# Projection of an inverted-bottleneck block: the fourth row tile beside the other three in TensorE's fourth column tile

## What was changed

Each half image has four row tiles. Before, each of the four was projected alone in three of the four column tiles. Now there are three groups per half: row tiles 0, 1 and 2 go as before in partitions 0 to 95 of a bank, and beside each of them the fourth column tile (partitions 96 to 127) computes 32 output channels of row tile 3. So row tile 3 is finished, 32 channels at a time, with the third group. `x1` has six steps in place of eight, with two additions each: one of 96 partitions for the tile of its own and one of 32 partitions, which moves its result from partitions 96 to 127 to those of the channels. The identity of the split tile is loaded to partitions 96 to 127 of `xc_0`, and the bias is copied there in the setup. The tables of the order are new for all engines.

```diff
+NPR = 2 * (NTH - 1)
 TIMES = {
     "PE": {
-        ... "proj": (17715, 17813, 17969, 18168, 18268, 18519, 18523, 18570),
-        "center 0": (17916, 18221, 18291, 18493, 18836, 18931, 19136, 19491),
+        ... "proj": (17724, 17872, 17979, 17998, 18120, 18153),
+        "center 0": (17944, 18265, 18277, 18339, 18380, 18522, 18696, 18861),
...
     "DVE": {
-        "x1": (17957, 18116, 18310, 18328, 18458, 18625, 18753, 19009), "rstd 0": (19545,),
+        "x1": (18335, 18383, 18462, 18673, 18745, 19096), "rstd 0": (19837,),
...
     "POOL": {
-        "norm_a": (7380, 7563, 10331, 12320, 12554, 12760, 13721, 14241), "gn 0": (24932,), "root 0": (25640,),
-        "root 1": (28036,),
+        "norm_a": (2245, 2298, 3298, 4019, 4530, 5386, 5455, 10126), "gn 0": (20768,), "root 0": (21305,),
+        "root 1": (23562,),
...
-    XC0 = sb("xc_0", [C, NPOS], fp32)
+    XC0FULL = sb("xc_0", [128, NPOS], fp32)
+    XC0 = XC0FULL[0:C, :]
+    SSPLIT = XC0FULL[C:128, :]
...
     def load_s(sp, a, t):
-        sp.wait_ge(sem["layer0_done"], at(NT * a + t - 1 if t >= 2 else 0))
-        sp.dma_start(RA[t % 2][:, :], s_dram[a, :, t * TW:(t + 1) * TW]).then_inc(s_loaded[t % 2], 16)
+        h, r = divmod(t, NTH)
+        if r == 1:
+            u = NTH * h + NTH - 1
+            sp.wait_ge(sem["layer0_done"], at(NPR * (a - 1) + (NTH - 1) * (h + 1)))
+            sp.dma_start(SSPLIT[:, NQ * h * TW:NQ * (h + 1) * TW].rearrange("p (m n) -> p m n", m=NQ),
+                         s_dram[a, :, u * TW:(u + 1) * TW].rearrange("(m p) n -> p m n", m=NQ)).then_inc(s_split[h], 16)
+        else:
+            k = (NTH - 1) * h + max(r - 1, 0)
+            u = NTH * h + max(r - 1, 0)
+            sp.wait_ge(sem["layer0_done"], at(NPR * a + k - 1 if k >= 2 else 0))
+            sp.dma_start(RA[k % 2][:, :], s_dram[a, :, u * TW:(u + 1) * TW]).then_inc(s_loaded[k % 2], 16)
...
             elif name == "proj":
-                t = arg[0]
-                if t == 0:
+                h, r = divmod(arg[0], NTH - 1)
+                if arg[0] == 0:
                     pe.wait_ge(sem["se_vector"], at(3 * (a + 1)))
                 wait_bank(pe, prev)
-                o = ring[bank][0:C, 0:TW]
-                for k in range(NCH):
-                    columns(o, WPS[:, k, :], tile(conv(k, t // NTH), t % NTH, 128), start=(k == 0), stop=False)
-                columns(o, WPS[:, NCH + t // NTH, :], tile(ACC4, t % NTH, 128), start=False, stop=True)\
-                    .then_inc(sem["projected"], 1)
+                for k in range(NCH + 1):
+                    weights = WPS[:, k if k < NCH else NCH + h, :]
+                    maps = conv(k, h) if k < NCH else ACC4
+                    start, stop = k == 0, k == NCH
+                    columns(ring[bank][0:C, 0:TW], weights, tile(maps, r, 128), start=start, stop=stop)
+                    last = mm(ring[bank][C:C + QUAD, 0:TW], weights[:, QUAD * r:QUAD * r + QUAD],
+                              tile(maps, NTH - 1, 128), start=start, stop=stop)
+                last.then_inc(sem["projected"], 1)
...
             elif name == "x1":
-                t = arg[0]
+                h, r = divmod(arg[0], NTH - 1)
+                k = arg[0]
+                t, u = NTH * h + r, NTH * h + NTH - 1
                 dve.wait_ge(stored[t], at(16 * (a - 1)))
-                dve.wait_ge(s_loaded[t % 2], at(16 * (NT // 2 * a + t // 2 + 1)))
-                dve.wait_ge(sem["projected"], at(NT * a + t + 1))
-                v.scalar_tensor_tensor(out=tile(XA, t), in0=ring[bank][0:C, 0:TW], scalar=B3[:, :],
-                                       in1=RA[t % 2][:, :], op0=ALU.add, op1=ALU.add)\
+                dve.wait_ge(s_loaded[k % 2], at(16 * (NPR // 2 * a + k // 2 + 1)))
+                dve.wait_ge(sem["projected"], at(NPR * a + k + 1))
+                v.scalar_tensor_tensor(out=tile(XA, t), in0=ring[bank][0:C, 0:TW], scalar=B3[0:C, 0:1],
+                                       in1=RA[k % 2][:, :], op0=ALU.add, op1=ALU.add)
+                dve.wait_ge(stored[u], at(16 * (a - 1)))
+                dve.wait_ge(s_split[h], at(16 * (a + 1)))
+                v.scalar_tensor_tensor(out=XA[QUAD * r:QUAD * r + QUAD, u * TW:(u + 1) * TW],
+                                       in0=ring[bank][C:128, 0:TW], scalar=B3[C:128, r:r + 1],
+                                       in1=SSPLIT[:, (NQ * h + r) * TW:(NQ * h + r + 1) * TW], op0=ALU.add, op1=ALU.add)\
                     .then_inc(sem["layer0_done"], 1)
```

More of the change, by code:

```diff
@@ L52 @@
     "SP": {
[L53 to L63, removed]
+        "load_x": (-1564, -893, 1317, 2167, 3551, 3617, 3925, 4007),
@@ new lines @@
+        "reload_x": (4008, 4732, 5046, 5217, 6369, 7387, 7923, 8812), "rstd_a": (5047,),
+        "fetch_a": (5476, 5516, 5549, 5718, 5755, 5769, 6070, 6389),
+        "save_s": (5847, 7173, 7258, 7601, 8387, 9009, 10492, 10644), "texp 0": (6941, 7020, 7362, 7709),
+        "texp 1": (10336, 10341, 10394, 10497), "texp 2": (11160, 11336, 12015, 12266),
+        "texp 3": (13821, 14122, 14170, 14540), "fetch_s": (17704, 17794, 17875, 18190, 19771, 19979, 19988, 19997),
+        "rstd 0": (20064,), "fetch 0": (20235, 20277, 20327, 20332, 20342, 20645, 21111, 21126), "rstd 1": (22651,),
@@ L64 @@
+        "fetch 1": (22668, 22679, 22801, 22949, 23113, 23401, 23418, 23627),
+        "shift": (24307, 24412, 24863, 24890, 25436, 25505, 25668, 25740), "rstd 2": (31132,),
+        "fetch 2": (31147, 31251, 31286, 31870, 33638, 33820, 33856, 33971),
+        "store": (34009, 36611, 36966, 37481, 37700, 37990, 38325, 39124),
     },
     "PE": {
-        "center_a": (3365, 3519, 3547, 3717, 3985, 4146, 4428, 4899),
-        "var_a": (3664, 3740, 3944, 4172, 4372, 4776, 4942, 5204), "expand 0": (6684, 6859, 7357, 7671, 8149),
[13 rows of a table removed]
@@ L81 @@
-        "combo": (25049, 25250, 25338, 25449, 25630, 25658, 26191, 26548),
[6 rows of a table removed]
+        "center_a": (3466, 3575, 3867, 4035, 4303, 4675, 4868, 5475),
+        "var_a": (3868, 4065, 4181, 4394, 4693, 5097, 5498, 5634), "expand 0": (6989, 7101, 7265, 7340, 7637),
[13 rows of a table added]
+        "combo": (25092, 25596, 25941, 26038, 26318, 26358, 26612, 26928),
[6 rows of a table added]
     },
     "ACT": {
-        "center_a": (3574, 3594, 3727, 3797, 4157, 4237, 4645, 5071), "expand 0": (6944, 7123, 7678, 7892, 8288),
[12 rows of a table removed]
-        "combo": (25122, 25371, 25453, 25755, 25861, 26118, 26231, 26798),
@@ L104 @@
-        "fold": (25169, 25760, 25828, 26114, 26148, 26460, 26929, 26980),
[4 rows of a table removed]
+        "center_a": (3892, 4083, 4235, 4352, 4679, 5278, 5343, 5422), "expand 0": (7246, 7598, 7756, 8227, 8285),
[12 rows of a table added]
+        "combo": (25404, 25572, 25812, 26104, 26326, 26601, 26964, 27229),
+        "fold": (25770, 25833, 26182, 26730, 26957, 27074, 27161, 27457),
[4 rows of a table added]
     },
     "DVE": {
-        "rstd_a": (5379,), "norm_a": (5750, 5783, 6037, 6665, 6805, 7192, 7448, 7467),
[13 rows of a table removed]
-        "gn_var 1": (27054,), "gn_affine 1": (27225,), "gn_weights": (27268,),
[4 rows of a table removed]
+        "rstd_a": (5168,), "norm_a": (5622, 5814, 5991, 6773, 6831, 7212, 7671, 7960),
[13 rows of a table added]
@@ L130 @@
+        "gn_var 1": (27487,), "gn_affine 1": (27751,), "gn_weights": (27774,),
[4 rows of a table added]
     },
     "POOL": {
-        "norm_a": (7380, 7563, 10331, 12320, 12554, 12760, 13721, 14241), "gn 0": (24932,), "root 0": (25640,),
-        "root 1": (28036,),
+        "norm_a": (2245, 2298, 3298, 4019, 4530, 5386, 5455, 10126), "gn 0": (20768,), "root 0": (21305,),
+        "root 1": (23562,),
     },
@@ L247, in program @@
     BN3 = sb("bn3", [C, 4], fp32)
-    B3 = sb("bn3_bias", [C, 1], fp32)
+    B3 = sb("bn3_bias", [128, NQ], fp32)
     TWZ = sb("w_toeplitz", [128, NGR * 3 * 2, 32], fp32)
@@ L289, in program @@
     s_stored = [nc.alloc_semaphore(f"s_stored{n}") for n in range(XSLOTS)]
+    s_split = [nc.alloc_semaphore(f"s_split{n}") for n in range(2)]
     s_loaded = [nc.alloc_semaphore(f"s_loaded{n}") for n in range(2)]
@@ L314, in program, with summed @@
     fetch_of = {fetch: n for n, fetch in enumerate(fetches)}
+    def summed(image, t):
+        h, r = divmod(t, NTH)
+        return NPR * image + (NTH - 1) * h + min(r, NTH - 2) + 1
     def tile(buf, t, p=C):
@@ L413, in wait_bank @@
         elif name == "proj":
-            pe.wait_ge(sem["layer0_done"], at(NT * i + a[0] + 1))
+            pe.wait_ge(sem["layer0_done"], at(NPR * i + a[0] + 1))
     def vector_newton(y, v, tmp, s, base):
@@ L485, in sync_steps @@
                 rstd_out("a", "a", "a", n + 1)
-                sp.wait_ge(sem["layer0_done"], at(NT * a))
+                sp.wait_ge(sem["layer0_done"], at(NPR * a))
             elif name == "fetch_a":
@@ L547, in sync_steps @@
                 t = arg[0]
-                sp.wait_ge(s_stored[t % XSLOTS], at(16 * (NT // XSLOTS * a + t // XSLOTS + 1)))
```

(14 more changed lines are left out.)

## What the kernel has to compute

```python
B, CIN, H, W = (32, 96, 56, 56)
MID, SEH, COUT, K = (576, 24, 96, 3)

def _L0_conv_ref(x, ...):                       # x is the channel-normalised image
    identity = x
    h = jnp.einsum('nchw,oc->nohw', x, w_exp)   # 96 -> 576
    h = jax.nn.silu(_bn(h, g1, b1, m1, v1))
    h = conv3x3_depthwise(h, w_dw)
    h = jax.nn.silu(_bn(h, g2, b2, m2, v2))
    s = h.mean(axis=(2, 3))
    s = jax.nn.silu(s @ w_se1.T + b_se1)
    s = jax.nn.sigmoid(s @ w_se2.T + b_se2)
    h = h * s[:, :, None, None]
    h = jnp.einsum('nchw,oc->nohw', h, w_proj)  # 576 -> 96, the projection
    h = _bn(h, g3, b3, m3, v3)
    return h + identity

x = x + _L0_conv_ref(_ln_c(x), ...)
t = t + _L0_ffn_ref(_ln_t(t), ...)              # quantised feed-forward, per token
x = x + _L1_conv_ref(_ln_c(x), ...)             # shifts, 1x1 convolutions, group norms
t = t + _L1_ffn_ref(_ln_t(t), ...)
```

## The kernel as it stood

| | before |
|---|---|
| median of 3 runs | 6097.97 us (6083.94 to 6098.44) |
| the profiled execution's own time | 6082.74 us |
| its span | 6080.9 us |
| PE busy | 5405.2 us, 89% |
| PE weight loads busy | 2754.9 us, 45% |
| DVE busy | 4828.3 us, 79% |
| ACT busy | 4189.5 us, 69% |
| POOL busy | 505.0 us, 8% |
| mean granted TensorE clock | 0.97 |

### Its profile

The page is one execution under the profiler, slowest core; times in us unless marked ns, Lnnn a source line. Parts: engine busy times, 40 slices in busy tenths (PEclk is TensorE's granted clock), DMA queues, the critical chain, the costliest instruction groups (busy, mean ns, idle before and its releaser), DMA issues.

```text
span 6080.9 us, 165237 instructions
## 1 busy us (share of the span) xinstructions
PE 5405.2 (89%) x67266; PEld 2754.9 (45%) x67266; DVE 4828.3 (79%) x7988; ACT 4189.5 (69%) x7517; POOL 505.0 (8%) x431
## 2 busy tenths in 40 slices
PE   2889999999999999999989999989999999999986
PEld 0344454444454444454444454444454444454442
DVE  4778877778977778987778977778977778877764
ACT  1457866667866667866667866667866667866666
POOL 1110000000000100000110000010000110000000
PEclk9999999999999999999999999999999999999998
DMA  1334433444433444433444433444433444433433
GB/s 52 81 96 112 115 95 97 110 111 113 114 98 95 111 109 113 114 99 95 112 107 113 114 96 98 110 110 113 114 96 97 110 110 113 114 96 97 109 79 75
DMA packets 467880, 625.01 MB, mean 103 GB/s; under 512 B 81218, under 2 KB 466691, under 8 KB 467035
## 3 DMA queue, kind: packets, MB, share of 16 engines
q1 hardware_dynamic: 467132, 614.44, 39.8%
HBM read 272.13 MB, written 78.68 MB: 58 GB/s over the span
## 4 chain that ended last, share of the span: by engine, by line
DVE 38%; PE 27%; issue 25%; POOL 4%; DMA 3%; ACT 1%; SPq 1%; DVEq 0%; POOLq 0%; ACTq 0%
PE bank L577 18%; DVE conv L943 16%; DVE hidden L994 4%; POOL x_in L1082 4%; DVE xn L986 3%; PE sums_a L584 2%; PE b_banks L577 2%; DVE g L981 2%; DMA x_in<-in_x 2%; DVE bn_stats L1009 2%; DVE x L1004 2%; PE bank L631 1%; DVE conv L940 1%; DVE ffn_out L1001 1%; PE sums_b L584 1%
## 5 line engine op out<-in xcount | busy, mean ns | idle before, releaser
L943 DVE SCALAR_TENSOR_TENSOR conv<-mid,w_dw,conv 128x1568 f32<-128x1568 f32 x1280 | 2337.2, 1844 | 3.9
L577 PE MATMUL bank<-conv,w_proj_gated 128*32 128x392 f32 x7680 | 872.0, 493 | 0.5 <-DVE w_proj_gated L957 0.5
L965 DVE SCALAR_TENSOR_TENSOR x<-bank,bn_bias,r_a 96x392 f32<-96x392 f32 x256 | 159.2, 622 | 772.4 <-PE bank L577 757.2
L577 PE MATMUL bank<-xc_a,w_exp 128*32 128x392 f32 x5376 | 690.5, 498 | 69.4 <-ACT mid L794 34.9
L739 PE MATMUL b_banks<-shifted,w_combo 128*32 128x392 f32 x6144 | 609.9, 509 | 128.8 <-DMA shifted<-g 64.9
L577 PE MATMUL bank<-x,centering 128*32 128x392 f32 x4608 | 637.1, 500 | 11.0 <-DVE x L1004 9.1
L631 PE MATMUL bank<-phases,w_toeplitz 128*32 128x392 f32 x6144 | 634.0, 492 | 0.0
L857 ACT ACTIVATE hidden<-b_banks 128x1176 f16<-128x1176 f32 x512 | 588.9, 1150 | 65.2 <-PE b_banks L577 62.6
L864 ACT ACTIVATE hidden<-hidden 128x1176 fp8e5<-128x1176 f16 x512 | 604.5, 1181 | 38.5 <-DVE hidden L994 38.5
L631 PE MATMUL bank<-phases_on,w_toeplitz 128*32 128x392 f32 x6144 | 629.5, 492 | 0.4 <-DMA phases_on<-phases 0.4
L577 PE MATMUL b_banks<-xn,w_q 128*32 128x392 fp8e5 x6144 | 463.8, 348 | 177.0 <-ACT hidden L857 104.1
(11 more groups left out here) (161 smaller groups left out, 8743.8 us busy)
## 6 DMA issues: line engine op xcount, KB each, us to landing
phases_on<-phases SPq DMA_DIRECT2D x1024, 101.5 KB, 2.6
shifted<-g SPq DMA_DIRECT2D x512, 149.6 KB, 2.7
x_in<-in_x SPq DMA_DIRECT2D x512, 147.0 KB, 3.0
shifted<-g SPq DMA_DIRECT2D x256, 199.5 KB, 3.0
r_a<-rstd_row_a SPq DMA_DIRECT2D x256, 147.0 KB, 3.1
x_plus_norm<-x_in SPq DMA_DIRECT2D x256, 147.0 KB, 2.9
r_a<-x_plus_norm SPq DMA_DIRECT2D x256, 147.0 KB, 2.2
r_b<-rstd_row_c SPq DMA_DIRECT2D x256, 147.0 KB, 2.9
```

The lines of the kernel that those rows point to most:

```text
L577: last = mm(o[j:j + QUAD, :], weights[:, j:j + QUAD], x, start=start, stop=stop)
L943: v.scalar_tensor_tensor(out=acc, in0=src, scalar=WDW[:, k, j:j + 1], in1=acc, op0=ALU.mult, op1=ALU.add).then_inc(convolved, 1)
```

## Forecast, written ahead of the run

The prediction took TensorE to bound the projection stage and mostly VectorE the rest of each image. 200 us saved less 20 us of additions gave 6098 - 180 = 5918 us; it predicted 5915 us, range 5850 to 6010 us.

## Timing with the edit

The kernel now needs 3.3% less time.

| | before | after |
|---|---|---|
| median | 6095.95 us (4 runs) | 5890.07 us (4 runs, 5881.07 to 5899.96) |
| ratio, with 95% interval | | 0.9666 [0.9644, 0.9689] |
| span of the profiled execution | 6080.9 us | 5893.7 us |
| PE busy | 5405.2 us | 5303.1 us |
| DVE busy | 4828.3 us | 4892.0 us |

The kernel is 206 us faster, inside the forecast range. The lines that answer to the earlier trace rows are these windows of the kernel after: the projection stage of one image (from the gated weights to the first depthwise tap), then the rest of it, and last the instructions on `w_proj_gated` alone.

A forecast was written before the change was run, and what follows sets the result against it.

The forecast's parts named there:

- four column tiles go at 80 to 82 ns per matmul: Projection stage, TensorE: 240 matmuls per image at 81 ns instead of 107 ns, 25.7 us becoming 19.4 us.
- The price of before, 107 ns with three column tiles: Projection before the change: 151 matmuls took 16.13 us, 107 ns each, so 240 take 25.7 us per image.
- 6.3 us of TensorE per image would be saved on the path: Projection stage, bound by TensorE: 6.3 us less per image, 200 us over 32 images.
- the additions hide, but for the last one's 0.6 us: VectorE in the projection stage: additions hide behind the next group's matmuls, except the last, 0.6 us per image, 20 us in all.
- the projection is worth 180 us net: Whole kernel: 200 us saved on TensorE less 20 us for the last additions, 6098 - 180 = 5918 us.
- the new order has no net effect: New order on all engines: may shorten or spoil other spots; given no net effect, only width in the range.
- The prediction's way to the slower side, 8 us of new waits per image outside the stage: VectorE outside the stage, 95% busy: 8 us new waits turn 5.6 us saving into 2.4 us loss, about 6175 us; slower 0.08.

## Afterwards

### Why the prediction came out near, with two terms off

**The main cause is the fourth column tile.** Every fourth row tile's matmuls now run beside those of the other three, so the projection needs 60 rounds of TensorE per image in place of 80 (a round being the matmuls that run beside each other, one per column tile), in a stage that TensorE bounds. With this alone, in the order of before, the kernel took 5940.7 us against 6087.4, a ratio of 0.9758: 147 of the 206 us. With the new order alone, and the old projection, it took 6076.5 us.

The table puts the four kernels side by side. Its first four rows are us per image, means of the same 25 images in the middle of each profiled execution, read from VectorE's timeline. The tap is the first step of the next depthwise sum, which waits for the last projection. The last two rows are VectorE's busy time and the rest of the span, over the whole execution.

| | before | new projection, old order | old projection, new order | both |
|---|---|---|---|---|
| gated weights to the end of the last projection | 33.14 | 27.06 | 30.84 | 23.94 |
| from there to the second tap | 1.49 | 2.38 | 1.49 | 2.37 |
| from there to the next gated weights | 147.76 | 148.33 | 149.97 | 150.12 |
| sum | 182.4 | 177.8 | 182.3 | 176.4 |
| VectorE busy | 4828.3 | 4929.0 | 4801.7 | 4892.0 |
| VectorE idle | 1252.6 | 1005.2 | 1276.4 | 1001.7 |

**That four column tiles go at 80 to 82 ns per matmul** was right. A round of four took 0.33 us in the trace, and with the fourth matmul left out a round of three took 0.33 us too, and the kernel 5877.5 us against 5890.1. The page "TensorE: Matmul & The Clock Gate" of the Trainium skill, section "Part 3: Packing small matmuls — row/col tiling", has the span of a pack as one matmul and some 4 ns for each further tile. In the rounds shown the fourth tile starts 0.04 us behind the first and ends 0.02 us behind the other three; in others it ends with them, so the trace agrees to 0.02 us. The price of before, 107 ns with three column tiles, was a little low: the 151 matmuls that it was read from were not all the projection's, and a stretch of 87 that were gives 0.33 us per round, 110 ns each.

**That 6.3 us of TensorE per image would be saved on the path** was nearly right. These are VectorE's rows from the gated weights to the second tap, before:

```profile
2957.74 0.66 DVE L955 TENSOR_TENSOR w_proj_gated<-w_proj,gate 128x480 f32<-128x480 f32 x1
2990.89 1.04 DVE L940 TENSOR_SCALAR conv<-mid,w_dw 128x1568 f32<-128x1568 f32 x1 [2.64 <-PE bank L577]
2992.38 1.84 DVE L943 SCALAR_TENSOR_TENSOR conv<-mid,w_dw,conv 128x1568 f32<-128x1568 f32 x1
```

and, with the new projection in the old order:

```profile
2889.47 0.66 DVE L977 TENSOR_TENSOR w_proj_gated<-w_proj,gate 128x480 f32<-128x480 f32 x1
2916.52 0.62 DVE L988 SCALAR_TENSOR_TENSOR x<-bank,bn_bias,r_a 96x392 f32<-96x392 f32 x1 [3.76 <-PE bank L679]
2917.16 0.63 DVE L992 SCALAR_TENSOR_TENSOR x<-bank,bn_bias,xc 32x392 f32<-32x392 f32 x1
2918.89 1.85 DVE L965 SCALAR_TENSOR_TENSOR conv<-mid,w_dw,conv 128x1568 f32<-128x1568 f32 x1
```

The wait for the last projection ends 33.15 us after the gate before, and 27.05 us after it now: 6.1 us less, where 6.3 were forecast.

**That the additions hide, but for the last one's 0.6 us,** was right in kind and a little low. Four more additions per image, 80 us of work, left the time where it was (5891.1 us), because the waits shrank by 80 us. From the end of the last projection to the second tap VectorE needs 2.37 us where it needed 1.49, so the last group costs 0.9 us more per image than before, where 0.6 was forecast. Moving the first tap ahead of these additions or behind them changed nothing in either order (5945.0 against 5940.7 us, 5888.9 against 5890.1 us).

**That the projection is worth 180 us net** was too high: 147. The two terms above leave 6.1 - 0.9 = 5.2 us per image; the period fell by 182.0 - 177.4 = 4.6. The other 0.6 us came back in the rest of the image, where VectorE is 95% busy. Which step takes them stays open.

**That the new order has no net effect** was the step that failed. On top of the new projection it is worth another 1%, 50 to 64 us: 5890 against 5941 and 5945 us in the old order. The two misses point in opposite directions, 33 us too much for the projection and at least 50 too little for the order, and that the forecast of 5915 us came near the 5890 measured is in part luck.

What the order does is seen in part. It shortens the stage: in windows that end with the last projection, TensorE spent 27.00 - 21.92 = 5.1 us on other matmuls alone in the old order, and 1.1 us in the new one.

```profile
2889.50:2916.50 27.00, 27.00 (x346) 14.50 (x341) 8.40 (x14) 5.94 (x14) 1.02 (x1) 1.00 0.42 119
```

By the table the stage lost 3.1 us per image and the rest gained 1.8. VectorE's waits for TensorE in the stage turned into other waits of nearly the same size, above all those for the late load of the identity (106.8 us), for layer 1's last convolution (88.0 us, 14.7 in the old order) and in front of `r_a` (86.6 us, 33.7 in the old order). Its idle time is the same in both orders, 1005.2 and 1001.7 us. What fell is its busy time, by 37 us, with the same instructions. Two groups became shorter, one that computes layer 1's group-norm coefficients (`gn_small`) and one that adds the feed-forward output to `x` (the first two lines are the old order, the last two the new one; us in total, mean ns, idle time before):

```profile
L1070 DVE TENSOR_TENSOR gn_small<-v_l,gn_small 96x1 f32<-96x1 f32 x64 | 33.3, 520 | 2.2
L1032 DVE TENSOR_TENSOR x<-x,ffn_out 96x392 f32<-96x392 f32 x512 | 308.5, 603 | 17.7
...
L1070 DVE TENSOR_TENSOR gn_small<-v_l,gn_small 96x1 f32<-96x1 f32 x64 | 9.9, 155 | 2.2
L1032 DVE TENSOR_TENSOR x<-x,ffn_out 96x392 f32<-96x392 f32 x512 | 288.8, 564 | 17.6
```

In the old order about one instruction of each group per image ran beside an addition on GpSimd and took 0.93 us in place of 0.16, or 1.26 in place of 0.56; in the new order one in the whole execution did. A third group (on `xc_a`, in the normalisation at the start of a layer) gave 15 us of it back. That this is the order's gain is read from the accounts and not shown: no run moved GpSimd's steps alone.

With the old projection the new order gave only 0.2% (6076.5 against 6087.4 us). VectorE's busy time fell there too, by 27 us, but its idle time grew by 24, as the stage lost 2.3 us per image and the rest gained 2.2. Why the idle time grows with one projection and not with the other isn't settled; no other places of the two added projections were tried. The prediction's way to the slower side, 8 us of new waits per image outside the stage, did not come: the rest of the image grew by 1.8 us with the order, less than the stage lost.

### What to carry to other kernels

If an output has 96 channels in column tiles of 32, try giving the idle fourth column tile pieces of another tile where TensorE bounds the stage; here it rode along for nothing. The price is paid in evacuation, one more VectorE operation per piece (0.63 us here, as much as for three times the partitions), so look first whether the reader waits in that stage. And when a change arrives with a new order, time both halves alone; a stage made shorter by moving work out of it is no gain until the period shows it. Read more than one image before you call a stage's length, and look at busy time as well as at waits: an order can change how long an instruction takes.

### What the runs showed of the hardware

An addition of 32 partitions, from partitions 96 to 127 of a bank to other partitions of SBUF, took 631 ns, one of 96 partitions 622 ns: the partitions left out save nothing.

A VectorE operation with two tensor inputs can take much longer beside an addition on GpSimd. With the new projection in the old order, 30 of 64 small subtractions that write `gn_small` ran beside such an addition and took 0.93 us each; the other 34 took 0.15 to 0.16 us:

```profile
2880.66 2.95 POOL L1110 TENSOR_TENSOR x_in<-x_in,xc_a 96x392 f32<-96x392 f32 x3
...
2882.69 0.93 DVE L1070 TENSOR_TENSOR gn_small<-v_l,gn_small 96x1 f32<-96x1 f32 x1
```

The granted clock follows the order and not the projection: 0.970 before, 0.969 and 0.971 in the two runs with the new projection in the old order, 0.951 with the old projection in the new order, 0.945 after. The kernel after is the fastest of them at the lowest clock. In the image looked at, the dip is in the part that VectorE bounds (window and its length, then busy us and instructions of PE, PE's weight loads, DVE, ACT and POOL, granted clock, DMA share, GB/s):

```profile
2980.00:2990.00 10.00, 8.59 (x134) 4.92 (x127) 9.73 (x26) 9.42 (x17) 0.96 (x4) 1.00 0.70 175
2990.00:3000.00 10.00, 6.89 (x44) 2.09 (x45) 9.97 (x15) 9.01 (x14) 0.00 (x0) 0.57 0.72 163
3000.00:3010.00 10.00, 10.00 (x132) 5.53 (x130) 6.72 (x13) 7.47 (x14) 0.00 (x0) 0.92 0.63 133
```

At 0.57, near the lower of the two levels (1.2 GHz of 2.4), TensorE is busy for 6.89 of 10 us while VectorE is busy for 9.97. In the next 10 us VectorE is busy for 6.72 only. No run here separates what this dip costs.
